# Perceiver block with a mixture of experts: high gate and up weights multiply high and low rows side by side in 416 columns

## Chip, cores and metric

One core of one Trainium2 chip. The metric is the device time of one execution in microseconds (us), the median of several runs.

## What is computed

The reference takes x (16 x 64 x 512) through three residual parts: a masked cross-attention, a self-attention with 16 heads, and a routed feed-forward part. The last is what matters here:

```python
large = _moe(x, Wg, Wu, Wd, cw_large)      # 32 experts, 512 -> 192 -> 512
small = _moe(x, cWg, cWu, cWd, cw_small)   # 16 experts of a pair each, 512 -> 128 -> 512
return (large + SMALL_SCALE * small).reshape(B, S, H)
...
g = jnp.einsum('th,ehi->eti', x2d, Wg)
u = jnp.einsum('th,ehi->eti', x2d, Wu)
a = jax.nn.silu(g) * u * cw.T[:, :, None]
return jnp.einsum('eti,eih->th', a, Wd)
```

Each of the 1024 tokens goes to 4 of the 32 large experts. All is float32.

## The kernel before

Stage one (0 to about 260 us) runs over 8 tiles of 128 tokens: both attentions, the third norm, the router, and lists of the tokens of each expert in DRAM. The change doesn't touch it.

Stage two runs over the 32 experts in order, two of them (a pair, the even one first) sharing one small expert. Up to 208 tokens of an expert (`CAP`) are taken at once. Products with float32 accuracy are made of three matmuls on rounded numbers (`F32R`): each operand is split into a high part, rounded by ACT, and a low part, the remainder, subtracted by DVE. high x high, low weight x high row and high weight x low row are added up in PSUM (`PARTS`). The order of the work is written out by hand, one list per engine (`step` of each engine), and semaphores (`sg`) join them. Every engine works strictly in the order of its list. For expert x (`x.e`), with x+1 the next:

- POOL gathers the rows of x+3 and adds the scaled outputs of x-1 to the result in DRAM. SP loads weights: those of x+2 once `gu_lo(x)` is through, the down weights of x+1 once `d_lo(x-1)` is.
- PE: `turn_rows(x+1)` transposes the gathered rows into `rows_ps`, which is all of the two-bank tile `tpair` (L900, L901). `gate_up(x)` (L926) makes three stripes of 128 outputs, each 4 chunks x 3 parts of 208 columns, the first two side by side in bank `xb`, the third in the first bank of `pair`; it waits for `mul_done`, the two products of x-1. `down(x-1)` (L964) has one block of 8 matmuls of 512 columns, or two where an expert has over 128 tokens. After an even x comes `pair_gate_up(x)` (L938): the small expert for both experts of the pair, 24 matmuls of 416 columns.
- ACT: `rows_hi(x+1)` (L1117) rounds the transposed rows, `gu_hi(x+1)` (L1121, and L1124 for an even x+1) the weights. Then silu of x in three pieces of 64 partitions (L1128 to L1130), `d_hi(x)` (L1148, L1151), `a_hi(x)` (L1156) and the first block of y of x-1 (L1166). After an even x also the pair's silu (L1141) and its rounding (L1160).
- DVE: `rows_lo(x+1)`, `gu_lo(x+1)` (both L1458, as all remainders), `multiply(x)` with two products (L1474, L1477), `d_lo(x)`, `a_lo(x)` (L1497, L1458), the second block of y (L1508), and after an even x the pair's product (L1483) and remainder.

After expert 31 a block `c` takes what an expert has over 208 tokens, without the split.

Of the kernel before, what the change touches and what calls it, by code (L numbers as in the profile page):

```python
# [48 lines left out]
def perceiver_moe(nc, x, ctx_in, mask, w_q, w_k, w_v, w_o, gate_w, Wg, Wu, Wd, cWg, cWu, cWd, out):  # L49
# [32 lines left out]
    with ExitStack() as stack:  # L82
# [6 lines left out]
        def flat(t):  # L89
            return t[:, :, :].rearrange("p a b -> p (a b)")  # L90
# [131 lines left out]
        xT = [sb(f"xT_{part}", [P, NC, 2, CAP], F32R) for part in ("hi", "lo")]  # L222
# [463 lines left out]
        def _(pe):  # L686
# [205 lines left out]
            for n, c in (("xT_full", 1), ("gu_done", 2), ("pair_gu_done", 1), ("y0_full", 1), ("y1_full", 1)):  # L892
                pe.sem_inc(sg[n], c * CREDIT)

            def turn_rows(x):

                pe.wait_ge(gathered[x.par], (x.half + 1) * (2 * DMA))
                pe.wait_ge(sg["xlo_done"], x.e + CREDIT)
                for c in range(NC):
                    nc.tensor.transpose(rows_ps[:, c, 0:P], xg[x.par][:, 0, c * P:(c + 1) * P], ident[:, :])  # L900
                    last = nc.tensor.transpose(rows_ps[:, c, P:CAP], xg[x.par][0:CAP2, 1, c * P:(c + 1) * P],  # L901
                                               ident[0:CAP2, 0:CAP2])
                last.then_inc(sg["xT_full"], 1)
# [9 lines left out]
            def gate_up(x):  # L913
                pe.wait_ge(sg["xlo_done"], x.e + 1 + CREDIT)
                pe.wait_ge(sg["wlo_done"], x.e + 1 + CREDIT)
                w = gu[x.par]

                parts = [[lambda p, c, s=s: w[p][:, c, s * P:(s + 1) * P] for s in range(2)],
                         [lambda p, c: w[p][:, c, 2 * P:3 * P]]]
                for j, group in enumerate(parts):  # L920
                    pe.wait_ge(sg["mul_done"], x.e * 2 + (j + 1 + 2 * CREDIT - 2))
                    for s, lhsT in enumerate(group):
                        dst = g_bank[j][:, s * CAP:(s + 1) * CAP]
                        for c in range(NC):
                            for n, (pw, px) in enumerate(PARTS):
                                last = nc.tensor.matmul(dst, lhsT(pw, c), xT[px][:, c, x.par, :],  # L926
                                                        start=(c == 0 and n == 0), stop=(c == NC - 1 and n == 2))
                    last.then_inc(sg["gu_done"], 1)

            def pair_gate_up(x):  # L930

                pe.wait_ge(sg["xlo_done"], x.e + 2 + CREDIT)
                pe.wait_ge(sg["pair_mul_done"], x.half + CREDIT)
                cw = cgu[x.pair_par]
                for s in range(2):
                    for c in range(NC):
                        for n, (pw, px) in enumerate(PARTS):
                            last = nc.tensor.matmul(pair_bank[s], cw[pw][:, s, c, :],  # L938
                                                    xT[px][:, c, :, :].rearrange("p a n -> p (a n)"),
                                                    start=(c == 0 and n == 0), stop=(c == NC - 1 and n == 2))  # L940
                last.then_inc(sg["pair_gu_done"], 1)
# [80 lines left out]
        def _(act):  # L1022
# [90 lines left out]
            def rows_hi(x):  # L1113
                act.wait_ge(sg["xT_full"], x.e + 1 + CREDIT)
                act.wait_ge(sg["gu_done"], (x.e - 1 + CREDIT) * 2)
                act.wait_ge(sg["pair_gu_done"], x.half + CREDIT)
                copy(xT[0][:, :, x.par, :], rows_ps[:, :, 0:CAP]).then_inc(sg["xhi_done"], 1)  # L1117
# [9 lines left out]
            def silu_large(n):  # L1127
                nc.scalar.activation(act_g[F2:P, 1, 0:n], g_bank[0][0:F2, 0:n], ACT.Silu)  # L1128
                nc.scalar.activation(act_g[0:F2, 0, 0:n], g_bank[0][F2:P, 0:n], ACT.Silu)
                return nc.scalar.activation(act_g[F2:P, 0, 0:n], g_bank[0][0:F2, n:2 * n], ACT.Silu)  # L1130

            def silu(x):

                act.wait_ge(sg["gu_done"], (x.e + CREDIT) * 2 + 1)
                act.wait_ge(sg["mul_done"], (x.e + CREDIT) * 2)
                silu_large(CAP).then_inc(sg["silu_done"], 1)
# [49 lines left out]
            def block_c(k):  # L1186
                act.wait_ge(sv["c_gu_done"], k + 1)
                silu_large(P)
# [8 lines left out]
        def _(dve):  # L1197
# [273 lines left out]
            def multiply(x):  # L1471
                dve.wait_ge(sg["alo_done"], x.e + CREDIT)
                dve.wait_ge(sg["silu_done"], x.e + 1 + CREDIT)
                v.tensor_tensor(act_a[F2:P, 1, :], act_g[F2:P, 1, :], g_bank[0][F2:P, CAP:2 * CAP],  # L1474
                                ALU.mult).then_inc(sg["mul_done"], 1)
                dve.wait_ge(sg["gu_done"], (x.e + CREDIT) * 2 + 2)
                v.tensor_tensor(act_a[:, 0, :], act_g[:, 0, :], g_bank[1][:, 0:CAP], ALU.mult).then_inc(  # L1477
# [108 lines left out]
```

## Time and profile before

| what | us |
|---|---|
| median of 3 runs | 625.52 (622.18 to 627.97) |
| the profiled execution | 623.12 |
| its span, first to last instruction | 621.2 |
| PE matmul busy in the span | 562.0 (90%) |
| DVE busy | 409.8 (66%) |
| ACT busy | 293.1 (47%) |
| POOL busy | 252.1 (41%) |

PE is TensorE, DVE VectorE, ACT ScalarE, POOL GpSimd, SP SyncE. Instructions of PE overlap in their records: the start of the next one tells what one costs, not its duration. Buffers are reused under their first names: `wqT`, `wkT` are raw gate and up weights, `woT` the small expert's, `wvT` raw down weights, `probs_buf` the activations, `ctx_sb` gathered rows and outputs. "bank" is any single PSUM bank.

### The profile page before, as it was taken

The numbers are of one execution on the slowest core, as the hardware profiler recorded it, in microseconds if no ns is written. First come the engines' busy times: TensorE is split into PE (matmuls) and PEld (weight loads), VectorE is DVE, ScalarE is ACT, GpSimd is POOL, SyncE is SP. The second block draws the span as 40 slices with busy tenths as digits, with TensorE's granted clock in tenths as the row PEclk, the third lists the DMA queues.
The fourth block names the chain that finished last, engine by engine and source line by source line (L and its number), as shares of the span: only waits on it lengthen the run. The fifth ranks groups of instructions, "written<-read, shape, count | busy, mean of one in ns | idle before, by whom it ended". The sixth has DMA issues, their size and how long they took to land.

```text
span 621.2 us, 13927 instructions
## 1 busy us (share of the span) xinstructions
PE 562.0 (90%) x4762; PEld 482.8 (78%) x4763; DVE 409.8 (66%) x818; ACT 293.1 (47%) x487; POOL 252.1 (41%) x211
## 2 busy tenths in 40 slices
PE   7799999999999995129999999999999999999992
PEld 6485877868687673129999999999899988999880
DVE  2336566767677667656887568657877688775731
ACT  2333333323242311217667457656776666865530
POOL 5000012122121212542466646475756566556342
PEclk9899999999999999559999999999999999999997
DMA  7910220303121000646887997898788998889642
GB/s 233 264 41 26 98 93 32 121 3 120 47 73 51 2 35 18 203 123 175 227 210 208 221 272 187 203 224 251 194 231 205 235 236 225 220 198 247 157 85 27
DMA packets 94961, 93.56 MB, mean 151 GB/s; under 512 B 30589, under 2 KB 64381, under 8 KB 94928
## 3 DMA queue, kind: packets, MB, share of 16 engines
q1 hardware_dynamic: 81232, 76.26, 42.1%
q0 software_dynamic: 13696, 16.85, 14.1%
q8 instruction: 21, 0.34, 0.2%
q14 instruction: 12, 0.10, 0.1%
HBM read 85.66 MB, written 18.40 MB: 168 GB/s over the span
## 4 chain that ended last, share of the span: by engine, by line
PE 74%; DMA 8%; DVE 6%; issue 4%; ACT 4%; POOL 2%; SPq 0%; ACTq 0%; POOLq 0%; DVEq 0%
PE bank L964 12%; PE bank L926 11%; PE bank L757 9%; PE bank L726 6%; PE tpair L699 6%; PE bank L938 5%; PE pair L938 5%; PE pair L926 5%; PE bank L787 4%; DMA out_dram<-ctx_sb,back 3%; PE bank L749 2%; PE pair L776 2%; PE bank L740 2%; DMA xn<-in_L_attn_w_k_dram 2%; PE tpair L900 2%
## 5 line engine op out<-in xcount | busy, mean ns | idle before, releaser
L633 POOL DMA_INDIRECT out_dram<-ctx_sb,back x64 | 125.5, 1961 | 115.2 <-DMA out_dram<-ctx_sb,back 56.1
L620 POOL DMA_INDIRECT ctx_sb<-xn_scratch,idx x64 | 69.9, 1092 | 34.2 <-issue 26.0
L543 POOL TENSOR_TENSOR rstd<-vare,neghalf 128x1 f32<-128x1 f32 x24 | 13.4, 558 | 160.4 <-DVE vare L1217 160.1
L926 PE MATMUL bank<-xT_hi,gu_hi 128*128 128x208 f32 x256 | 73.0, 285 | 4.3 <-DVE probs_buf L1474 4.3
L926 PE MATMUL bank<-xT_hi,gu_lo 128*128 128x208 f32 x256 | 70.8, 277 | 0.0
L926 PE MATMUL bank<-xT_lo,gu_hi 128*128 128x208 f32 x256 | 70.7, 276 | 0.0
L926 PEld LDWEIGHTS bank<-xT_hi,gu_hi 128*128 128x128 f32 x256 | 49.7, 194 | 5.2 <-DVE probs_buf L1474 4.2
L594 POOL DMA_INDIRECT list_scratch<-entry,slot x32 | 33.0, 1030 | 48.5 <-DVE slot L1348 25.8
L926 PEld LDWEIGHTS bank<-xT_lo,gu_hi 128*128 128x128 f32 x256 | 49.7, 194 | 0.0
L926 PEld LDWEIGHTS bank<-xT_hi,gu_lo 128*128 128x128 f32 x256 | 49.7, 194 | 0.0
L900 PE MATMUL tpair<-ident,ctx_sb 128*128 128x128 f32 x128 | 27.7, 283 | 20.3 <-DMA ctx_sb<-xn_scratch,idx 20.3
L1458 DVE TENSOR_TENSOR gu_lo<-wqT,gu_hi 128x1536 fp32r<-128x1536 f32 x16 | 28.1, 1759 | 19.6 <-ACT cgu_hi L1124 19.4
L1458 DVE TENSOR_TENSOR dn_lo<-wvT,dn_hi 128x1024 fp32r<-128x1024 f32 x32 | 39.1, 1222 | 1.2 <-ACT cdn_hi L1151 0.7
L1141 ACT ACTIVATE probs_buf<-pair 128x416 f32<-128x416 f32 x16 | 8.3, 517 | 66.5 <-PE bank L938 66.5
L964 PE MATMUL bank<-dn_hi,aT_hi 128*128 128x512 f32 x98 | 39.0, 398 | 0.6 <-DVE aT_lo L1458 0.6
L1458 DVE TENSOR_TENSOR xT_lo<-tpair,xT_hi 128x832 fp32r<-128x832 f32 x32 | 32.6, 1020 | 9.1 <-ACT xT_hi L1117 9.1
L964 PE MATMUL bank<-dn_lo,aT_hi 128*128 128x512 f32 x98 | 38.4, 392 | 0.0
L1483 DVE SCALAR_TENSOR_TENSOR probs_buf<-probs_buf,bank 128x416 f32<-128x416 f32 x16 | 9.4, 588 | 43.3 <-ACT probs_buf L1141 43.3
L1117 ACT CAST xT_hi<-tpair 128x832 fp32r<-128x832 f32 x32 | 27.1, 847 | 19.6 <-PE tpair L901 19.4
L900 PEld LDWEIGHTS tpair<-ident,ctx_sb 128*128 128x128 f32 x128 | 18.7, 146 | 21.6 <-issue 17.1
L926 PE MATMUL pair<-xT_hi,gu_hi 128*128 128x208 f32 x128 | 35.1, 274 | 0.0
L926 PE MATMUL pair<-xT_hi,gu_lo 128*128 128x208 f32 x128 | 35.1, 274 | 0.0
(229 smaller groups left out, 1566.5 us busy)
## 6 DMA issues: line engine op xcount, KB each, us to landing
wvT<-in_L_ffn_Wd_dram SPq DMA_DIRECT2D x33, 256.0 KB, 5.2
wvT<-in_L_ffn_Wd_dram SPq DMA_DIRECT2D x66, 128.0 KB, 5.9
ctx_sb<-in_ctx_dram SPq DMA_DIRECT2D x8, 1024.0 KB, 5.3
wqT<-in_L_ffn_Wg_dram SPq DMA_DIRECT2D x17, 384.0 KB, 3.7
wqT<-in_L_ffn_Wu_dram SPq DMA_DIRECT2D x17, 384.0 KB, 5.6
wkT<-in_L_ffn_Wg_dram SPq DMA_DIRECT2D x16, 384.0 KB
wkT<-in_L_ffn_Wu_dram SPq DMA_DIRECT2D x16, 384.0 KB
woT<-in_L_ffn_cWg_dram SPq DMA_DIRECT2D x17, 256.0 KB, 5.0
```

What stands on the lines that cost most here:

```text
L594: nc.gpsimd.indirect_dma_start(list_dram, bass.IndirectOffsetOnAxis(ap=slot[:, x.par, k:k + 1], axis=0), entry[:, x.par, k, :], None).then ...
L620: return nc.gpsimd.indirect_dma_start(dst, None, xn_dram, bass.IndirectOffsetOnAxis(ap=at, axis=0), bounds_check=B * S - 1, oob_is_err=False)
L633: return nc.gpsimd.indirect_dma_start(of, bass.IndirectOffsetOnAxis(ap=at, axis=0), src, None, bounds_check=B * S - 1, oob_is_err=False, c ...
L699: last = nc.tensor.transpose(dst, src, ident[0:size, 0:size])
L726: last = nc.tensor.matmul(dst, lhsT[:, c, :], rhs[:, c, :], start=(c == 0), stop=(c == NC - 1))
L757: last = nc.tensor.matmul(dst[:, ec * P:(ec + 1) * P], wT[w][:, dc, ec * P:(ec + 1) * P], xn2T[:, dc, :], start=(dc == 0), stop=(dc == NC ...
L900: nc.tensor.transpose(rows_ps[:, c, 0:P], xg[x.par][:, 0, c * P:(c + 1) * P], ident[:, :])
L926: last = nc.tensor.matmul(dst, lhsT(pw, c), xT[px][:, c, x.par, :], start=(c == 0 and n == 0), stop=(c == NC - 1 and n == 2))
L938: last = nc.tensor.matmul(pair_bank[s], cw[pw][:, s, c, :], xT[px][:, c, :, :].rearrange("p a n -> p (a n)"), start=(c == 0 and n == 0), s ...
L964: last = nc.tensor.matmul(y_bank[blk][:, :], lhsT, rhs, start=(n == 0), stop=(n == len(terms) - 1))
L1117: copy(xT[0][:, :, x.par, :], rows_ps[:, :, 0:CAP]).then_inc(sg["xhi_done"], 1)
L1458: return v.tensor_tensor(dst_of(parts[1]), src, plain(dst_of(parts[0])), ALU.subtract)
```

## The change

The high and low parts of the transposed rows now lie side by side in one tile `xT_both`, 416 numbers a chunk. One matmul multiplies the high weights with both at once: its first 208 columns get high x high, its last 208 get high weight x low row. A second one of 208 columns adds low weight x high row to the first half. Each stripe fills 416 columns and takes a bank of its own; the third bank is `tp[1]`, the second half of `tpair`. The halves of each bank are added afterwards: ACT copies the second half to SBUF (`g_low`, in `qT`, `kT`, `v_sb`, free by then), DVE adds the first half from PSUM (`g_sum`), and silu and the products read the sums. New semaphores: `low_done` counts copies, `sum_done` sums. PE waits in `gate_up(x)` before the third stripe for `rows_lo(x+1)` (`xlo_done`), since `tp[1]` holds the rows of x+1, and before `turn_rows(x+2)` for the third sum of x. The first two stripes wait for sums of x-1 in place of `mul_done`. In the diff, lines of "..." are left out.

```diff
--- before.py
+++ after.py
@@ -219,7 +219,8 @@
-        xT = [sb(f"xT_{part}", [P, NC, 2, CAP], F32R) for part in ("hi", "lo")]
+        xT_both = sb("xT_both", [P, NC, 2, 2, CAP], F32R)
+        xT = [xT_both[:, :, :, part, :] for part in range(2)]
...
         xg = [ctx_sb[:, n, 0:2, :] for n in range(2)]
@@ -230,9 +231,12 @@
         back = [sb(f"back{n}", [P, 2, 2], I32) for n in range(4)]
         rows_ps = tpair[:, :, :].rearrange("p a b -> p (a b)").rearrange("p (c n) -> p c n", c=NC)
         g_bank = [xb, pair[:, 0, :], pair[:, 1, :]]
+        part_bank = [xb, pair[:, 0, :], tp[1]]
+        g_sum = [flat(qT)[:, 0:CAP], flat(kT)[:, 0:CAP], v_sb[:, 0:CAP]]
+        g_low = [flat(qT)[:, CAP:2 * CAP], flat(kT)[:, CAP:2 * CAP], v_sb[:, CAP:2 * CAP]]
         pair_bank = [pair[:, 1, 0:2 * CAP], vl[:, 0:2 * CAP]]
         y_bank = [qo, ko]
...
@@ -889,13 +893,15 @@
             ranks(end)
 
 
-            for n, c in (("xT_full", 1), ("gu_done", 2), ("pair_gu_done", 1), ("y0_full", 1), ("y1_full", 1)):
+            for n, c in (("xT_full", 1), ("gu_done", 3), ("pair_gu_done", 1), ("y0_full", 1), ("y1_full", 1)):
                 pe.sem_inc(sg[n], c * CREDIT)
 
             def turn_rows(x):
 
                 pe.wait_ge(gathered[x.par], (x.half + 1) * (2 * DMA))
                 pe.wait_ge(sg["xlo_done"], x.e + CREDIT)
+                if x.ahead(-2) is not None:
+                    pe.wait_ge(sg["sum_done"], (x.e - 1) * 3)
                 for c in range(NC):
                     nc.tensor.transpose(rows_ps[:, c, 0:P], xg[x.par][:, 0, c * P:(c + 1) * P], ident[:, :])
                     last = nc.tensor.transpose(rows_ps[:, c, P:CAP], xg[x.par][0:CAP2, 1, c * P:(c + 1) * P],
@@ -915,16 +921,21 @@
                 pe.wait_ge(sg["wlo_done"], x.e + 1 + CREDIT)
                 w = gu[x.par]
 
-                parts = [[lambda p, c, s=s: w[p][:, c, s * P:(s + 1) * P] for s in range(2)],
-                         [lambda p, c: w[p][:, c, 2 * P:3 * P]]]
-                for j, group in enumerate(parts):
-                    pe.wait_ge(sg["mul_done"], x.e * 2 + (j + 1 + 2 * CREDIT - 2))
-                    for s, lhsT in enumerate(group):
-                        dst = g_bank[j][:, s * CAP:(s + 1) * CAP]
-                        for c in range(NC):
-                            for n, (pw, px) in enumerate(PARTS):
-                                last = nc.tensor.matmul(dst, lhsT(pw, c), xT[px][:, c, x.par, :],
-                                                        start=(c == 0 and n == 0), stop=(c == NC - 1 and n == 2))
+                for j, dst in enumerate(part_bank):
+                    if j < 2:
+                        if x.ahead(-1) is not None:
+                            pe.wait_ge(sg["sum_done"], x.e * 3 - 2 + j)
+                    elif x.ahead(1) is not None:
+                        pe.wait_ge(sg["xlo_done"], x.e + 2 + CREDIT)
+                    else:
+                        pe.wait_ge(sg["sum_done"], x.e * 3)
+                    for c in range(NC):
+                        lhsT = [w[p][:, c, j * P:(j + 1) * P] for p in range(2)]
+                        nc.tensor.matmul(dst[:, 0:2 * CAP], lhsT[0],
+                                         xT_both[:, c, x.par, :, :].rearrange("p a n -> p (a n)"),
+                                         start=(c == 0), stop=False)
+                        last = nc.tensor.matmul(dst[:, 0:CAP], lhsT[1], xT[0][:, c, x.par, :],
+                                                start=False, stop=(c == NC - 1))
                     last.then_inc(sg["gu_done"], 1)
 
             def pair_gate_up(x):
@@ -936,7 +947,7 @@
                     for c in range(NC):
                         for n, (pw, px) in enumerate(PARTS):
                             last = nc.tensor.matmul(pair_bank[s], cw[pw][:, s, c, :],
-                                                    xT[px][:, c, :, :].rearrange("p a n -> p (a n)"),
+                                                    xT[px][:, c, :, :],
                                                     start=(c == 0 and n == 0), stop=(c == NC - 1 and n == 2))
                 last.then_inc(sg["pair_gu_done"], 1)
 
@@ -1112,7 +1123,7 @@
 
             def rows_hi(x):
                 act.wait_ge(sg["xT_full"], x.e + 1 + CREDIT)
-                act.wait_ge(sg["gu_done"], (x.e - 1 + CREDIT) * 2)
+                act.wait_ge(sg["gu_done"], (x.e - 1 + CREDIT) * 3)
                 act.wait_ge(sg["pair_gu_done"], x.half + CREDIT)
                 copy(xT[0][:, :, x.par, :], rows_ps[:, :, 0:CAP]).then_inc(sg["xhi_done"], 1)
 
@@ -1124,16 +1135,21 @@
                     last = copy(cgu[x.pair_par][0][:, :, :, :], raw_c)
                 last.then_inc(sg["whi_done"], 1)
 
-            def silu_large(n):
-                nc.scalar.activation(act_g[F2:P, 1, 0:n], g_bank[0][0:F2, 0:n], ACT.Silu)
-                nc.scalar.activation(act_g[0:F2, 0, 0:n], g_bank[0][F2:P, 0:n], ACT.Silu)
-                return nc.scalar.activation(act_g[F2:P, 0, 0:n], g_bank[0][0:F2, n:2 * n], ACT.Silu)
+            def silu_large(n, first, second):
+                nc.scalar.activation(act_g[F2:P, 1, 0:n], first[0:F2, 0:n], ACT.Silu)
+                nc.scalar.activation(act_g[0:F2, 0, 0:n], first[F2:P, 0:n], ACT.Silu)
+                return nc.scalar.activation(act_g[F2:P, 0, 0:n], second[0:F2, 0:n], ACT.Silu)
 
             def silu(x):
 
-                act.wait_ge(sg["gu_done"], (x.e + CREDIT) * 2 + 1)
+                if x.ahead(-1) is not None:
+                    act.wait_ge(sg["sum_done"], x.e * 3)
+                for j in range(3):
+                    act.wait_ge(sg["gu_done"], (x.e + CREDIT) * 3 + j + 1)
+                    copy(g_low[j], part_bank[j][:, CAP:2 * CAP]).then_inc(sg["low_done"], 1)
+                act.wait_ge(sg["sum_done"], x.e * 3 + 2)
                 act.wait_ge(sg["mul_done"], (x.e + CREDIT) * 2)
-                silu_large(CAP).then_inc(sg["silu_done"], 1)
+                silu_large(CAP, g_sum[0], g_sum[1]).then_inc(sg["silu_done"], 1)
 
             def pair_silu(x):
                 act.wait_ge(sg["pair_gu_done"], x.half + 1 + CREDIT)
@@ -1185,7 +1201,7 @@
             act.wait_ge(pads_zero, 1)
             def block_c(k):
                 act.wait_ge(sv["c_gu_done"], k + 1)
-                silu_large(P)
+                silu_large(P, g_bank[0], g_bank[0][:, P:2 * P])
                 nc.scalar.activation(act_g[:, 2, 0:P], g_bank[2][:, 0:P], ACT.Silu).then_inc(sv["c_silu_done"], 1)
 
             experts(act, step)
@@ -1470,11 +1486,15 @@
 
             def multiply(x):
                 dve.wait_ge(sg["alo_done"], x.e + CREDIT)
+                dve.wait_ge(sg["mul_done"], (x.e + CREDIT) * 2)
+                for j in range(3):
+                    dve.wait_ge(sg["low_done"], x.e * 3 + j + 1)
+                    v.tensor_tensor(g_sum[j], part_bank[j][:, 0:CAP], g_low[j], ALU.add).then_inc(sg["sum_done"], 1)
                 dve.wait_ge(sg["silu_done"], x.e + 1 + CREDIT)
-                v.tensor_tensor(act_a[F2:P, 1, :], act_g[F2:P, 1, :], g_bank[0][F2:P, CAP:2 * CAP],
+                dve.wait_ge(sg["sum_done"], x.e * 3 + 3)
+                v.tensor_tensor(act_a[F2:P, 1, :], act_g[F2:P, 1, :], g_sum[1][F2:P, :],
                                 ALU.mult).then_inc(sg["mul_done"], 1)
-                dve.wait_ge(sg["gu_done"], (x.e + CREDIT) * 2 + 2)
-                v.tensor_tensor(act_a[:, 0, :], act_g[:, 0, :], g_bank[1][:, 0:CAP], ALU.mult).then_inc(
+                v.tensor_tensor(act_a[:, 0, :], act_g[:, 0, :], g_sum[2], ALU.mult).then_inc(
                     sg["mul_done"], 1)
 
             def pair_multiply(x):
```

**PE**, the step of an odd expert in the loop: transposes of the next expert's rows, then the stripes of `gate_up` ("bank" is `xb`, "pair" its first bank, "tpair" `tp[1]`). Before:

```order
L900 MATMUL tpair<-ident,ctx_sb 128x128 [waits xlo_done]
L901 MATMUL tpair<-ident,ctx_sb 128x80
...
L926 MATMUL bank<-xT_hi,gu_hi 128x208 [waits mul_done]
L926 MATMUL bank<-xT_hi,gu_lo 128x208
L926 MATMUL bank<-xT_lo,gu_hi 128x208
...
L926 MATMUL pair<-xT_hi,gu_hi 128x208 [waits mul_done]
L926 MATMUL pair<-xT_hi,gu_lo 128x208
L926 MATMUL pair<-xT_lo,gu_hi 128x208
```

After:

```order
L906 MATMUL tpair<-ident,ctx_sb 128x128 [waits sum_done]
L907 MATMUL tpair<-ident,ctx_sb 128x80
...
L934 MATMUL bank<-xT_both,gu_hi 128x416 [waits sum_done]
L937 MATMUL bank<-xT_both,gu_lo 128x208
...
L934 MATMUL pair<-xT_both,gu_hi 128x416 [waits sum_done]
L937 MATMUL pair<-xT_both,gu_lo 128x208
...
L934 MATMUL tpair<-xT_both,gu_hi 128x416 [waits xlo_done]
L937 MATMUL tpair<-xT_both,gu_lo 128x208
```

The first stripes of the two were 24 matmuls before (the next row shown is the first of the third stripe). Now each stripe has 4 pairs of matmuls in its own bank, the transposes wait for a sum, and the third stripe for `xlo_done`.

**ACT**, the same step, from rounding the next rows on (`qT`, `kT`, `v_sb` hold the low halves and the sums). Before:

```order
L1117 CAST xT_hi<-tpair 128x4x208 [waits pair_gu_done]
...
L1121 CAST gu_hi<-wqT 128x1536 [waits gu_loaded0]
L1124 CAST cgu_hi<-woT 128x1024 [waits c_loaded]
...
L1128 ACTIVATE probs_buf<-bank 64x208 [waits mul_done,gu_done]
L1129 ACTIVATE probs_buf<-bank 64x208
L1130 ACTIVATE probs_buf<-bank 64x208
...
L1148 CAST dn_hi<-wvT 128x1024 [waits y1_full,y0_full]
```

After:

```order
L1128 CAST xT_both<-tpair 128x4x208 [waits pair_gu_done]
...
L1132 CAST gu_hi<-wqT 128x1536 [waits gu_loaded0]
L1135 CAST cgu_hi<-woT 128x1024 [waits c_loaded]
...
L1149 COPY qT<-bank 128x208 [waits gu_done]
...
L1149 COPY kT<-pair 128x208 [waits gu_done]
...
L1149 COPY v_sb<-tpair 128x208 [waits gu_done]
...
L1151 REGISTER_ALU [waits sum_done]
L1139 ACTIVATE probs_buf<-qT 64x208 [waits mul_done]
L1140 ACTIVATE probs_buf<-qT 64x208
L1141 ACTIVATE probs_buf<-kT 64x208
...
L1164 CAST dn_hi<-wvT 128x1024 [waits y1_full,y0_full]
```

Three copies stand ahead of silu, and silu and the rounding of the down weights now stand behind a wait for DVE's sums.

**DVE**, the same step, from the remainder of the next rows on. Before:

```order
L1458 TENSOR_TENSOR xT_lo<-tpair,xT_hi 128x4x208 [waits xhi_done]
L1458 TENSOR_TENSOR gu_lo<-wqT,gu_hi 128x1536 [waits whi_done]
L1458 TENSOR_TENSOR cgu_lo<-woT,cgu_hi 128x1024
...
L1474 TENSOR_TENSOR probs_buf<-probs_buf,bank 64x208 [waits silu_done]
...
L1477 TENSOR_TENSOR probs_buf<-probs_buf,pair 128x208 [waits gu_done]
L1458 TENSOR_TENSOR dn_lo<-wvT,dn_hi 128x1024 [waits dhi_done]
```

After:

```order
L1474 TENSOR_TENSOR xT_both<-tpair,xT_both 128x4x208 [waits xhi_done]
L1474 TENSOR_TENSOR gu_lo<-wqT,gu_hi 128x1536 [waits whi_done]
L1474 TENSOR_TENSOR cgu_lo<-woT,cgu_hi 128x1024
...
L1492 TENSOR_TENSOR qT<-bank,qT 128x208 [waits low_done]
...
L1492 TENSOR_TENSOR kT<-pair,kT 128x208 [waits low_done]
...
L1492 TENSOR_TENSOR v_sb<-tpair,v_sb 128x208 [waits low_done]
...
L1495 TENSOR_TENSOR probs_buf<-probs_buf,kT 64x208 [waits sum_done,silu_done]
L1497 TENSOR_TENSOR probs_buf<-probs_buf,v_sb 128x208
L1474 TENSOR_TENSOR dn_lo<-wvT,dn_hi 128x1024 [waits dhi_done]
```

The three sums stand where the products stood, behind the remainders of the next expert's rows and weights, and the products follow them.

## Rows read from the trace of the kernel before

**Rows 1.** Busy time of each engine in two stretches, by windows.

```profile
288.35:590.03 301.68, 297.41 (x2049) 278.73 (x2048) 224.38 (x300) 198.86 (x300) 178.00 (x115) 1.00 0.85 217
250.00:270.00 20.00, 1.75 (x10) 1.54 (x9) 15.43 (x51) 2.86 (x4) 8.42 (x9) 0.50 0.51 145
```

The columns are: stretch, us, busy us of PE, PEld, DVE, ACT, POOL (instructions), granted clock, DMA share, GB/s.

**Rows 2.** Waits of PE from 270 to 610 us: total, times, longest.

```profile
PE bank L926 <- DVE probs_buf L1474: 4.3, 5, 1.0
```

**Rows 3.** Chain of work, pieces of PE: start us, us, what, instructions.

```profile
417.57 3.69 PE bank L964 x16
...
421.99 2.71 PE bank L926 x24
424.70 1.34 PE pair L926 x12
426.04 1.86 PE bank L964 x8
427.89 2.25 PE pair L938 x12
430.15 2.27 PE bank L938 x12
...
440.61 2.93 PE bank L926 x24
```

**Rows 4.** Timeline of ACT from 432 us: start, us, instruction.

```profile
432.44 0.52 ACT L1141 ACTIVATE probs_buf<-pair 128x416 f32<-128x416 f32 x1 [3.67 <-PE bank L938]
433.62 0.54 ACT L1160 CAST aTc_hi<-probs_buf 128x416 fp32r<-128x416 f32 x1 [0.66 <-DVE probs_buf L1483]
434.06 0.85 ACT L1117 CAST xT_hi<-tpair 128x832 fp32r<-128x832 f32 x1
434.80 1.48 ACT L1121 CAST gu_hi<-wqT 128x1536 fp32r<-128x1536 f32 x1
436.18 1.05 ACT L1124 CAST cgu_hi<-woT 128x1024 fp32r<-128x1024 f32 x1
437.25 0.34 ACT L1128 ACTIVATE probs_buf<-bank 64x208 f32<-64x208 f32 x1
...
438.31 1.05 ACT L1148 CAST dn_hi<-wvT 128x1024 fp32r<-128x1024 f32 x1
441.00 0.54 ACT L1156 CAST aT_hi<-probs_buf 128x416 fp32r<-128x416 f32 x1 [1.63 <-DVE probs_buf L1477]
441.44 0.68 ACT L1166 ACTIVATE ctx_sb<-bank,back 128x512 f32<-128x512 f32 x1
```

**Rows 5.** Timeline of DVE in the same stretch.

```profile
432.99 0.59 DVE L1483 SCALAR_TENSOR_TENSOR probs_buf<-probs_buf,bank 128x416 f32<-128x416 f32 x1 [2.26 <-ACT probs_buf L1141]
...
434.94 1.02 DVE L1458 TENSOR_TENSOR xT_lo<-tpair,xT_hi 128x832 fp32r<-128x832 f32 x1 [0.16 <-ACT xT_hi L1117]
437.26 1.76 DVE L1458 TENSOR_TENSOR gu_lo<-wqT,gu_hi 128x1536 fp32r<-128x1536 f32 x1 [1.29 <-ACT cgu_hi L1124]
438.94 1.22 DVE L1458 TENSOR_TENSOR cgu_lo<-woT,cgu_hi 128x1024 fp32r<-128x1024 f32 x1
440.18 0.38 DVE L1474 TENSOR_TENSOR probs_buf<-probs_buf,bank 64x208 f32<-64x208 f32 x1
440.59 0.37 DVE L1477 TENSOR_TENSOR probs_buf<-probs_buf,pair 128x208 f32<-128x208 f32 x1
440.88 1.22 DVE L1458 TENSOR_TENSOR dn_lo<-wvT,dn_hi 128x1024 fp32r<-128x1024 f32 x1
442.13 0.37 DVE L1497 TENSOR_TENSOR aT_hi<-probs_buf,aT_hi 64x208 fp32r<-64x208 f32 x1
442.51 0.38 DVE L1458 TENSOR_TENSOR aT_lo<-probs_buf,aT_hi 128x208 fp32r<-128x208 f32 x1
442.81 0.74 DVE L1508 TENSOR_SCALAR ctx_sb<-bank,back 128x512 f32<-128x512 f32 x1
```

**Rows 6.** Timeline of PE, first matmul of the last `down`.

```profile
597.10 0.50 PE L964 MATMUL bank<-dn_hi,aT_hi 128*128 128x512 f32 x1 [0.62 <-DVE aT_lo L1458]
```

More of the change, by code:

```diff
@@ L232, in perceiver_moe @@
         g_bank = [xb, pair[:, 0, :], pair[:, 1, :]]
+        part_bank = [xb, pair[:, 0, :], tp[1]]
+        g_sum = [flat(qT)[:, 0:CAP], flat(kT)[:, 0:CAP], v_sb[:, 0:CAP]]
+        g_low = [flat(qT)[:, CAP:2 * CAP], flat(kT)[:, CAP:2 * CAP], v_sb[:, CAP:2 * CAP]]
         pair_bank = [pair[:, 1, 0:2 * CAP], vl[:, 0:2 * CAP]]
         y_bank = [qo, ko]
-        names_b = ("xT_full xhi_done xlo_done whi_done wlo_done gu_done silu_done mul_done dhi_done dlo_done ahi_done "
+        names_b = ("sum_done low_done xT_full xhi_done xlo_done whi_done wlo_done gu_done silu_done mul_done dhi_done dlo_done ahi_done "
                    "alo_done y0_full y1_full y0_done y1_done pair_gu_done pair_silu_done pair_mul_done pair_ahi_done "
```

## The prediction

> **What bounds the kernel now.** I read the profile in this order. First the busy time by stretch: from the first pair's last matmul to the last pair's gate matmuls (288.35 to 590.03 us) PE is busy 297.4 of 301.7 us at a granted clock of 1.00, DVE 224.4 and ACT 198.9 [rows 1]. So the expert stage, 48% of the span, is PE's. Second the waits of PE there: only 4.3 us in five waits, all of them for the first product of DVE (L1474) [rows 2]. Third the chain of PE pieces [rows 3]. A piece "L926 x24" and one "L926 x12" are `gate_up`, "L964" is `down` (x16 two blocks of tokens, x8 one), the two "L938 x12" are `pair_gate_up`, and the gap from 417.57 + 3.69 = 421.26 to 421.99 is `turn_rows`. Per-piece costs: `turn_rows` 0.73, `gate_up` 2.71 + 1.34 = 4.05, `down` 3.69 or 1.86, `pair_gate_up` 4.52 us. A pair with two double downs is 2 x (0.73 + 4.05 + 3.69) + 4.52 = 21.5 us, with nothing between the pieces. Last, what ACT and DVE do from the end of one `pair_gate_up` (432.42) on [rows 4, 5]. They are not PE-bound there: ACT and DVE hand work to each other without a pause, and the first product of expert 15 starts at 440.18, and PE, whose down had one block only, starts at 440.61 [rows 3, 5]. With one block in `down` the ACT/DVE chain is thus already the longer one, with two blocks it has about 1 us to spare. That is all the slack the change can use.
>
> **Part 1, the matmuls.** Removed per expert: 36 of 208 columns at 2.71/24 = 0.113 us, 4.05 us. Added: 12 of 416 columns and 12 of 208. The 416 form stands in `pair_gate_up`, 2.25/12 = 0.188 us [rows 3]. Sum 12 x (0.188 + 0.113) = 3.61 us, 1.20 us for each of the three banks: 0.44 us less per expert, 14 us over 32 experts if PE stays the bound. Bounds: by the rate of the 512-column form of `down`, 3.69/16 = 0.231, 416 columns are 0.187, the low end; the high end is two of 208, 0.226, which leaves no gain (12 x 0.339 = 4.07).
>
> The rows show 0.113 us for 208 columns and 0.188 for 416, so doubling the columns adds 0.075. The Trainium skill, "TensorE: Matmul & The Clock Gate", section "Back-to-back issue gap", has an isolated matmul cost its columns over 2.4 GHz plus 2.5 ns, and says that in a stream the weight load counts too. By the isolated formula the new mix would be 12 x (0.176 + 0.089) = 3.18 us, 28 us saved in all. The trace disagrees at 208 columns, and I use its numbers.
>
> **Part 2, the halves.** ACT gets three copies 128x208 per expert: 64x208 from PSUM is 0.34 us and 128x416 is 0.52 [rows 4], so 0.35 each (0.30 to 0.45). DVE gets three adds of one PSUM and one SBUF operand, the form of the second product: 0.37 us, next start 0.41 later [rows 5] (0.30 to 0.45). Silu now reads SBUF: 0.34 to 0.36 as before (0.25 at the least). These 1.05 and 1.2 us per expert are small, and by busy time both engines have room [rows 1]. What counts is where they stand: silu now waits for two sums, and the sums stand on DVE behind `rows_lo` and `gu_lo` of the next expert.
>
> **Part 3, two new waits of PE.** The third stripe goes into `tp[1]`, half of the tile that `turn_rows` fills. So (a) the third stripe of expert x waits for `rows_lo(x+1)`, and (b) `turn_rows(x+2)` waits for all three sums of x. Behind either wait stands everything of PE. I walk one pair on the clock of [rows 3 to 5]; zero is 432.25, where the next transposes of PE start, and L names are those of before.
>
> ACT and DVE up to the pair's second weight remainder keep their times: `rows_hi` 434.06 to 434.91, `rows_lo` 434.94 to 435.96, `gu_hi` and its pair part to 437.23, `gu_lo` and its pair part on DVE 437.26 to 440.16.
> - Expert 15: PE transposes 0.73, two stripes 2.40: 435.4. Wait (a) until 435.96 + 0.05 = 436.0: 0.6 us. Third stripe to 437.2, `down(14)`, one block, to 439.1 (two: 440.9).
> - The ACT copies run 437.25 to 438.3, hidden. The DVE sums start at 440.18, 440.59, 441.00, the last ends at 441.38. Wait (b) until 441.43: 2.4 us, or 0.5 after a double down.
> - ACT: silu waits for the second sum, 441.00 to 442.06, `d_hi` (1.05) to 443.13, `a_hi` to 443.57, its y 443.47 to 444.15, `rows_hi(17)` to 444.90. Before, silu and `d_hi` were over at 439.36.
> - DVE: products to 442.87, `d_lo` waits for `d_hi` and ends at 444.38, `a_lo` 445.17, y 445.83, `rows_lo(17)` 446.77.
> - PE: transposes 442.16, two stripes of expert 16 to 444.6. Wait (a) until 446.82: 2.2 us. Third stripe 448.02, `down(15)` 449.88 (one block) or 451.71, `pair_gate_up` 4.52: 454.4 or 456.2.
>
> So a pair takes 22.15 us when the odd expert's down has one block and 24.0 with two; the even expert's down is hidden behind wait (b). Between 288.35 and 590.03 there are 15 pairs; among the odd experts 1 to 29 six have two blocks (5, 7, 9, 11, 27, 29 by the x16 pieces). 9 x 22.15 + 6 x 24.0 = 343.4 against 301.7 [rows 1]: **+41.7 us**. The matmul gain is in this already; only the third stripe of the even expert lies on the path.
>
> **Edges.** After the last `pair_gate_up` (590.03) the last down started at 597.10 [rows 6], 7.1 later. Now: the pair's silu, product and rounding 1.9, the low copy of the third stripe waits for PE and ends at 4.15, silu 5.2, `d_hi` 6.25, `d_lo` 7.5, `a_lo` 8.3: +1.2. The first expert saves its 0.4 with nothing in its way: -0.4. From the last down on the kernel is unchanged.
>
> Sum: 41.7 + 1.2 - 0.4 = +42.5 us on the profiled execution of 623.1 us: 665.6. The median of the runs is 2.4 above it, so 668.
>
> **Transfers.** Loads of weights start by `wlo_done` and `dlo_done` of DVE and get 11.5 us a step for what now takes 10; POOL's adds likewise. I cost them at nothing.
>
> **Bounds of the sum.** The path of a pair holds two adds and three silu instructions. At the low ends that is 2 x 0.10 + 3 x 0.09 = 0.47 us less in each of 15 pairs, -7; at the high ends +2. PE stops three times a pair; its first piece after a stop is 2.93 instead of 2.71 us [rows 3], of which later starts show 0.03: 45 stops x 0.03 to 0.22 is +1 to +10.
>
> **Rivals.**
> 1. *The waits are hidden (other side).* The ACT engine is idle 3.67 us before the pair's silu [rows 4], longer still after a double down. If rounding the next rows ran in that time, third stripe and transposes would never wait, PE would stay the bound, and the time would be 625.5 - 14 = 611. It decides at 0.9 us of new waiting per pair, the gain of two experts. Against: `rows_hi(x+1)` needs `turn_rows(x+1)`, which PE does only after `pair_gate_up`, and ACT's idle time lies before it; the walk has 5.2 us of waits. Chance 3%; another 2% for something in between, within 1%.
> 2. *Only the ACT/DVE loop binds.* If the even expert's wait (a) is hidden in pairs with a double down, all pairs take the loop's 22.15: 15 x 22.15 = 332.3, +30.6, with the edges 657. For: after a double down ACT starts the pair with nothing left over. Against: `rows_lo(17)` stands behind nine DVE instructions that begin with the sums. Chance 15%.
> 3. *416 columns cost two of 208.* Only the third stripe of the even expert is on the path: 4 x 0.038 x 15 = +2, 670. Chance 5%.
> 4. *The clock falls in the stops.* It was 0.50 (1.2 GHz) while PE was busy 1.75 of 20 us, and 1.00 in the expert stage [rows 1]. If third stripe, down and `pair_gate_up` ran at half clock in all pairs, 1.2 + 1.9 + 4.5 = 7.6 us more each: 780. Against: PE stays busy some 17 of 22 us with no stop over 2.5. Chance 4%. The Trainium skill, "TensorE: Matmul & The Clock Gate", section "Why this matters for your kernels", warns that idle gaps between bursts of matmuls bring the clock back to half; whether stops of some 2 us do so, no row of the expert stage shows.
>
> **How the numbers follow.** Forecast 71%, 668 us, alone 658 to 680. Range 650 to 682: low end rival 2 with the cheap adds, high end the sum with dear adds and restarts (+12) and rival 3. A measurement of this kernel can tell about 1% from no change. Faster 3%, same 2%, slower 95%.
>
> **What would show it.** In the profile after: matmul groups of 0.30 us per two; PE waiting in every step for `xT_both` of DVE (some 0.6 and 2.2 us alternately) before the third stripe, and for the third sum before odd transposes (0.5 or 2.4); ACT waiting for the second sum before silu; PE busy near 82% in the stage at clock 1.00; pairs of 22.2 and 24 us. Wrong if PE shows no waits for `rows_lo`, if pairs stay at 19 to 21.5, or if the clock shows 0.5 between stops.

## The result

The changed kernel takes 683.5 us (median of 4 runs, 680.9 to 688.5), the kernel before 626.8 beside it: ratio 1.094 (1.089 to 1.099), 57 us slower. One of the four runs of the kernel before (636.2) was a slow one and is left out of the ratio. The direction and the places of the waits came as forecast; 668 was 15 us too low.

From the page of the changed kernel, its span and busy line:

```profile
span 682.6 us, 13575 instructions
...
PE 576.9 (85%) x4378; PEld 484.4 (71%) x4379; DVE 439.6 (64%) x914; ACT 316.8 (46%) x583; POOL 261.1 (38%) x211
```

Its busy time in stretches (columns as in [rows 1]); the first stretch is the one between the first and the last pair, the next two are a third stripe with the down behind it, the first at full clock, the second with the clock falling in it; the last two are PE's stop before the second of these and a piece of the work behind the stop:

```profile
288.52:650.33 361.81, 312.31 (x1689) 280.17 (x1688) 254.84 (x394) 221.02 (x392) 187.97 (x115) 0.94 0.71 182
450.23:453.36 3.13, 3.13 (x17) 2.80 (x17) 2.45 (x4) 1.15 (x4) 3.02 (x1) 1.00 0.37 89
472.34:477.07 4.73, 4.73 (x16) 4.12 (x17) 3.30 (x6) 2.38 (x5) 4.31 (x2) 0.64 0.73 162
470.10:472.30 2.20, 0.00 (x0) 0.00 (x0) 2.19 (x5) 2.16 (x4) 0.00 (x0) 1.00 1.01 370
473.30:476.00 2.70, 2.70 (x9) 2.38 (x9) 1.60 (x4) 1.34 (x4) 2.40 (x2) 0.50 0.47 79
```

The 15 pairs take 361.8 us where they took 301.7 [rows 1]. PE was idle 4 us there and is now idle 50. It is also busy longer, 312 against 297 us, with less work, and its mean clock is 0.94. The waits of PE, against one row of 4.3 us [rows 2]:

```profile
PE tpair L934 <- DVE xT_both L1474: 42.3, 30, 2.3
PE tpair L906 <- DVE v_sb L1492: 7.2, 5, 1.8
```

The first is wait (a), 30 times, the second wait (b), 5 times (four of 1.7 to 1.8 us and one of 0.16). Now one pair, to be laid beside the walk of the prediction. PE's `pair_gate_up` was over at 457.84 (the next transposes' start). ACT from there, as in [rows 4]:

```profile
458.04 0.52 ACT L1157 ACTIVATE probs_buf<-pair 128x416 f32<-128x416 f32 x1 [1.75 <-PE bank L949]
...
463.17 0.35 ACT L1149 COPY v_sb<-tpair 128x208 f32<-128x208 f32 x1
466.43 0.38 ACT L1139 ACTIVATE probs_buf<-qT 64x208 f32<-64x208 f32 x1 [2.91 <-DVE kT L1492]
...
467.20 0.38 ACT L1141 ACTIVATE probs_buf<-kT 64x208 f32<-64x208 f32 x1
467.60 1.05 ACT L1164 CAST dn_hi<-wvT 128x1024 fp32r<-128x1024 f32 x1
...
469.58 0.84 ACT L1128 CAST xT_both<-tpair 128x832 fp32r<-128x832 f32 x1
```

DVE, as in [rows 5], and the third stripe and down of PE that follow:

```profile
464.53 1.22 DVE L1474 TENSOR_TENSOR cgu_lo<-woT,cgu_hi 128x1024 fp32r<-128x1024 f32 x1
465.66 0.37 DVE L1492 TENSOR_TENSOR qT<-bank,qT 128x208 f32<-128x208 f32 x1
465.95 0.36 DVE L1492 TENSOR_TENSOR kT<-pair,kT 128x208 f32<-128x208 f32 x1
466.23 0.37 DVE L1492 TENSOR_TENSOR v_sb<-tpair,v_sb 128x208 f32<-128x208 f32 x1
467.61 0.37 DVE L1495 TENSOR_TENSOR probs_buf<-probs_buf,kT 64x208 f32<-64x208 f32 x1 [1.02 <-ACT probs_buf L1141]
...
468.68 1.22 DVE L1474 TENSOR_TENSOR dn_lo<-wvT,dn_hi 128x1024 fp32r<-128x1024 f32 x1 [0.29 <-ACT dn_hi L1164]
...
471.28 1.01 DVE L1474 TENSOR_TENSOR xT_both<-tpair,xT_both 128x832 fp32r<-128x832 f32 x1
```

```profile
472.34 0.45 PE L934 MATMUL tpair<-xT_both,gu_hi 128*128 128x416 f32 x1 [2.31 <-DVE xT_both L1474]
472.64 0.27 PE L937 MATMUL tpair<-xT_both,gu_lo 128*128 128x208 f32 x1
...
473.26 0.59 PE L934 MATMUL tpair<-xT_both,gu_hi 128*128 128x416 f32 x1
...
473.82 0.59 PE L934 MATMUL tpair<-xT_both,gu_hi 128*128 128x416 f32 x1
...
474.38 0.67 PE L975 MATMUL bank<-dn_hi,aT_hi 128*128 128x512 f32 x1
```

The reader sees the walk come true: the third sum ends 8.8 us after the pair's end (forecast 9.1), silu 9.7 (9.8), the row remainder 14.45 (14.5), and PE goes on at 14.5 after a stop of 2.3. Then comes what was not in the sum: two matmuls start 0.56 us after the two before (473.26, 473.82) instead of 0.30. In the earlier pair at full clock they stand like this:

```profile
450.91 0.37 PE L934 MATMUL tpair<-xT_both,gu_hi 128*128 128x416 f32 x1
451.12 0.26 PE L937 MATMUL tpair<-xT_both,gu_lo 128*128 128x208 f32 x1
451.22 0.37 PE L934 MATMUL tpair<-xT_both,gu_hi 128*128 128x416 f32 x1
```

TensorE's clock fell from 2.4 to 1.2 GHz after the stop: the granted clock is 1.00 while PE stands (470.10 to 472.30) and 0.50 once it works again (473.30 to 476.00). Fourteen of the 15 even experts 2 to 30 have a stop of 2.3 us, and in ten of them this happens (third stripes at 304.85, 328.56, 352.53 and the seven from 472.34 to 615.45). There the third stripe takes 1.69 to 2.13 us instead of 1.29, and the down behind it 2.6 to 3.0 instead of 1.84 (4.7 to 4.8 instead of 3.68 with two blocks): 16.0 us together, 1.6 each time. Behind the stops of 0.4 to 0.6 us of the odd experts 3 to 29 it never fell. It fell once more in the first pair, after a stop of 2.25 us before the third stripe of expert 1 (294.11); the transposes behind that still waited 0.16 us for the third sum, so at least most of this fall cost nothing.

### The profile page after: what moved, and what is told of

The parts are those of the page before. It is cut to its first block, busy times and chain, and to the rows that moved or that the text cites. A ratio compares the mean times of both kernels' runs of the same rounds, so it can differ in the third digit from the quotient of the medians.

```text
span 682.6 us, 13575 instructions
## 1 busy us (share of the span) xinstructions
PE 576.9 (85%) x4378; PEld 484.4 (71%) x4379; DVE 439.6 (64%) x914; ACT 316.8 (46%) x583; POOL 261.1 (38%) x211
## 4 chain that ended last, share of the span: by engine, by line
PE 53%; DVE 14%; ACT 11%; issue 10%; DMA 7%; POOL 2%; SPq 1%; ACTq 1%; DVEq 1%; POOLq 0%
PE bank L975 8%; PE bank L761 8%; PE bank L730 5%; PE tpair L703 5%; PE bank L949 5%; PE pair L949 5%; PE bank L791 4%; PE tpair L934 4%; ACT dn_hi L1164 3%; DVE xT_both L1474 2%; DVE cgu_lo L1474 2%; PE bank L753 2%; PE pair L780 2%; ACT cgu_hi L1135 2%; PE bank L744 2%
## 5 line engine op out<-in xcount | busy, mean ns | idle before, releaser
L934 PE MATMUL tpair<-xT_both,gu_hi 128*128 128x416 f32 x128 | 48.9, 427 | 42.3 <-DVE xT_both L1474 42.3
L934 PE MATMUL bank<-xT_both,gu_hi 128*128 128x416 f32 x128 | 44.4, 395 | 0.0
L906 PEld LDWEIGHTS tpair<-ident,ctx_sb 128*128 128x128 f32 x128 | 18.8, 147 | 33.4 <-issue 19.0
L934 PE MATMUL pair<-xT_both,gu_hi 128*128 128x416 f32 x128 | 41.6, 375 | 0.0
L1474 DVE TENSOR_TENSOR gu_lo<-wqT,gu_hi 128x1536 fp32r<-128x1536 f32 x16 | 28.2, 1762 | 19.6 <-ACT cgu_hi L1135 19.4
L1474 DVE TENSOR_TENSOR xT_both<-tpair,xT_both 128x832 fp32r<-128x832 f32 x32 | 32.6, 1019 | 9.0 <-ACT xT_both L1128 8.8
L949 PE MATMUL bank<-xT_both,cgu_hi 128*128 128x416 f32 x128 | 36.9, 349 | 0.0
L949 PE MATMUL pair<-xT_both,cgu_hi 128*128 128x416 f32 x128 | 36.9, 349 | 0.0
L937 PE MATMUL tpair<-xT_both,gu_lo 128*128 128x208 f32 x128 | 36.4, 284 | 0.0
L1128 ACT CAST xT_both<-tpair 128x832 fp32r<-128x832 f32 x32 | 27.1, 847 | 19.2 <-PE tpair L907 19.0
L1164 ACT CAST dn_hi<-wvT 128x1024 fp32r<-128x1024 f32 x32 | 33.6, 1049 | 0.8
L937 PE MATMUL bank<-xT_both,gu_lo 128*128 128x208 f32 x128 | 33.9, 264 | 0.0
```

The source lines that it names most:

```text
L934: nc.tensor.matmul(dst[:, 0:2 * CAP], lhsT[0], xT_both[:, c, x.par, :, :].rearrange("p a n -> p (a n)"), start=(c == 0), stop=False)
L937: last = nc.tensor.matmul(dst[:, 0:CAP], lhsT[1], xT[0][:, c, x.par, :], start=False, stop=(c == NC - 1))
L949: last = nc.tensor.matmul(pair_bank[s], cw[pw][:, s, c, :], xT[px][:, c, :, :], start=(c == 0 and n == 0), stop=(c == NC - 1 and n == 2))
L1164: last = copy(dn[x.par][0][:, :, :], raw_d[x.par])
L1474: return v.tensor_tensor(dst_of(parts[1]), src, plain(dst_of(parts[0])), ALU.subtract)
```

## The experiments

Theory A: the 15 pairs have the length of the walk, set by ACT and DVE, and the rest is the clock. The rivals are in the expectations. Two series, each beside the kernel before (627.4 and 625.0 us).

### The stop filled: clock_held

```diff
                 for j, dst in enumerate(part_bank):
+                    if j == 2 and x.par == 0:
+                        pe.wait_ge(sg["pair_silu_done"], x.half + CREDIT)
+                        for _ in range(18):
+                            nc.tensor.matmul(pair[:, 1, 2 * CAP:512], w[0][:, 0, 0:P],
+                                             xT[0][:, 0, x.par, 0:512 - 2 * CAP], start=True, stop=True)
```

> The changed kernel, with 18 matmuls of 96 columns without use put into the stop before the third stripe of every even expert (they write columns of a bank that nobody reads). Theory A (the 15 pairs have the length of the walk, and the rest of the loss is TensorE's clock, which falls to 1.2 GHz after the 2.3 us stop in 10 of them): the granted clock in the expert stage is 1.00 instead of 0.94, the third stripe after the stop takes 1.29 us in every pair, and the time falls from 683 by some 16 to 664 to 671, though PE does more work. Theory B (the rest is in waits, not in the clock): 683 or a little more.

Measured 673.0 us (671.3 to 675.1), ratio 1.072 (1.068 to 1.076), against 1.094 without the fill: the way of theory A, 2 us above its range. Two stretches of the same length, first the changed kernel, then this one:

```profile
300.00:600.00 300.00, 258.50 (x1406) 232.30 (x1405) 212.61 (x330) 185.41 (x328) 163.06 (x100) 0.95 0.73 189
```

```profile
300.00:600.00 300.00, 282.66 (x1701) 259.61 (x1702) 219.55 (x340) 194.20 (x343) 171.46 (x102) 0.99 0.77 195
```

PE does 288 matmuls of no use (18 in each of 16 experts), and the expert stage is shorter. The clock is 0.99 instead of 0.95, and the 15 pairs take 346.8 us (295.37 to 642.13) instead of 361.8: 23.9 to 24.1 with a double down of the odd expert, 22.1 to 22.3 without, but for the first (23.95) and one more (23.3). That is the walk, forecast 24.0 and 22.15, 343.4 in all. The whole time falls by 10.5 us and not by 15. In this profile the first pair was over 6.9 us later: the first transposes of the stage started 3.9 later (276.55 instead of 272.67), and the first expert, which has no stop to fill, took 3.0 longer, 2.2 of them for the 18 matmuls. The edit doesn't touch what stands ahead of the stage; in the profiles of the ten kernels its start lies anywhere from 271.9 (the kernel before) to 276.6.

### The third stripe in a bank of its own: own_bank, with either wait put back

```diff
-        part_bank = [xb, pair[:, 0, :], tp[1]]
+        part_bank = [xb, pair[:, 0, :], pair[:, 1, :]]
...
-                if x.ahead(-2) is not None:
-                    pe.wait_ge(sg["sum_done"], (x.e - 1) * 3)
...
-                    elif x.ahead(1) is not None:
-                        pe.wait_ge(sg["xlo_done"], x.e + 2 + CREDIT)
                     else:
-                        pe.wait_ge(sg["sum_done"], x.e * 3)
+                        if x.ahead(-1) is not None:
+                            pe.wait_ge(sg["sum_done"], x.e * 3)
+                        pe.wait_ge(sg["pair_silu_done"], x.half + x.par + CREDIT)
...
                 pe.wait_ge(sg["pair_mul_done"], x.half + CREDIT)
+                pe.wait_ge(sg["sum_done"], x.e * 3 + 3)
```

> The changed kernel with the third stripe in the second bank of `pair` instead of half of `tpair`, so that neither wait (a) nor wait (b) is needed; PE waits for the pair's silu and, before pair_gate_up, for the third sum. Theory A (ACT and DVE in their order are a loop of some 22.2 us a pair by themselves, as silu stands behind the sums and the sums behind the next weights): only about 10 us of the 42 go, and a part of the clock loss: 656 to 664, pairs near 22.2 us, PE now waiting before down and pair_gate_up. Theory C (the shared bank's two waits are the loss): PE is the bound again, 611 to 620.

663.3 us (661.9 to 665.2), ratio 1.057 (1.053 to 1.060), within theory A's range: both waits are gone and 36 us of the loss stay. PE's waits:

```profile
PE pair L948 <- DVE v_sb L1491: 19.6, 16, 2.0
PE bank L974 <- DVE aT_lo L1473: 11.9, 15, 2.4
PE bank L932 <- DVE qT L1491: 6.8, 5, 1.8
```

They moved: PE now waits for DVE ahead of `pair_gate_up`, of down and of the first stripe. The wait before `pair_gate_up` is one that this layout itself asks for, since `pair_gate_up` writes the bank of the third stripe; a bank that nothing else uses was not tried. Nine pairs take 21.7 to 22.4 us and six 23.2 to 23.7; in these six `pair_gate_up` takes 6.2 us instead of 4.65, with the clock fallen in it (0.50 from 332.5 to 335.0 in the first). The granted clock is 0.96 between 300 and 600 us. So the two waits on the shared bank were not most of the loss (theory C falls); where the clock holds, what ACT and DVE do in their order takes 22 us a pair.

The two waits apart, in the third stripe `if x.ahead(1) is not None: pe.wait_ge(sg["xlo_done"], x.e + 2 + CREDIT)` for (a), the removed lines of `turn_rows` for (b):

> own_bank plus wait (a) alone: the third stripe waits for the next expert's row remainder, which its bank doesn't need. Theory A, now with the clock: wait (a) of the even experts (2.2 us a pair) is what the shared bank costs beside the loop, and it is the stop after which the clock falls: back to 680 to 686, pairs of 22.2 and 24 us plus 1.6 where the clock falls. Rival: wait (b) or the bank itself costs it: 663 as own_bank.

> own_bank plus wait (b) alone: the transposes wait for the third sum of the expert before. Theory A: in own_bank PE waits for DVE a little later anyway, before the first stripe, down or pair_gate_up, so the wait costs nothing: 660 to 667. Rival (wait (b) is a cost of its own, 2.4 us in each pair with a single down): 675 to 685.

Wait (a): 687.9 us (686.4 to 689.8), ratio 1.099 (1.096 to 1.103), the changed kernel's whole loss and 2 us above the range expected. Wait (b): 662.5 (660.6 to 665.0), ratio 1.059 (1.055 to 1.063), the same as own_bank within the intervals and as theory A expected. PE's waits of the first:

```profile
PE pair L934 <- DVE xT_both L1475: 50.8, 30, 3.6
```

Wait (b) cost nothing although PE stood in it 22.5 us, since that time was taken from the waits behind it. Its granted clock between 300 and 600 us is 0.94, below own_bank's 0.96, with the time the same: there a lower clock cost nothing that shows.

```profile
PE tpair L906 <- DVE v_sb L1493: 22.5, 15, 3.1
PE pair L950 <- DVE v_sb L1493: 10.2, 8, 1.8
PE bank L976 <- DVE aT_lo L1475: 2.4, 1, 2.4
```

### One half of the change at a time: matmuls_only, sums_only

Both on top of own_bank. The first drops the copies and sums and lets silu and the products read the first halves in PSUM, with `mul_done` as in the kernel before; its output leaves out high weight x low row. PE waits for `mul_done` before `pair_gate_up` too, since the third stripe has the same bank:

```diff
-                for j in range(3):
-                    act.wait_ge(sg["gu_done"], (x.e + CREDIT) * 3 + j + 1)
-                    copy(g_low[j], part_bank[j][:, CAP:2 * CAP]).then_inc(sg["low_done"], 1)
-                act.wait_ge(sg["sum_done"], x.e * 3 + 2)
+                act.wait_ge(sg["gu_done"], (x.e + CREDIT) * 3 + 2)
...
-                silu_large(CAP, g_sum[0], g_sum[1]).then_inc(sg["silu_done"], 1)
+                silu_large(CAP, part_bank[0], part_bank[1]).then_inc(sg["silu_done"], 1)
```

> As own_bank, but the low halves are neither copied nor added: the output leaves out high weight x low row. ACT and DVE do what they did in the kernel before, PE has the new matmuls. Theory A: the ACT/DVE chain of the kernel before is already as long as PE's work in pairs with single downs, so of the 14 us of matmul time only some 4 are seen: 620 to 624. Theory D (PE alone bounds the stage): 611 to 613.

The second puts the old matmuls back, all in the first half of each bank, and keeps copies and sums. As both halves are now the same numbers, DVE takes their maximum in place of the sum:

```diff
-                        nc.tensor.matmul(dst[:, 0:2 * CAP], lhsT[0],
-                                         xT_both[:, c, x.par, :, :].rearrange("p a n -> p (a n)"),
-                                         start=(c == 0), stop=False)
-                        last = nc.tensor.matmul(dst[:, 0:CAP], lhsT[1], xT[0][:, c, x.par, :],
-                                                start=False, stop=(c == NC - 1))
+                        for n, (pw, px) in enumerate(PARTS):
+                            last = nc.tensor.matmul(dst[:, 0:CAP], lhsT[pw], xT[px][:, c, x.par, :],
+                                                    start=(c == 0 and n == 0), stop=(c == NC - 1 and n == 2))
...
-                    copy(g_low[j], part_bank[j][:, CAP:2 * CAP]).then_inc(sg["low_done"], 1)
+                    copy(g_low[j], part_bank[j][:, 0:CAP]).then_inc(sg["low_done"], 1)
...
-                    v.tensor_tensor(g_sum[j], part_bank[j][:, 0:CAP], g_low[j], ALU.add).then_inc(sg["sum_done"], 1)
+                    v.tensor_tensor(g_sum[j], part_bank[j][:, 0:CAP], g_low[j], ALU.max).then_inc(sg["sum_done"], 1)
```

> As own_bank, but with the 36 matmuls of 208 columns of the kernel before, all in the first half of each bank; ACT copies that half and DVE takes the maximum of the two equal halves, so the copies and sums are there with their waits and the matmul gain is not. Theory A: the sums and the order they stand in cost +33 us on the kernel before by themselves: 655 to 663, the same as own_bank, since PE is not the bound in either. Theory E (copies and sums are hidden beside PE): 626 to 630.

Matmuls alone: 624.0 us (620.4 to 628.3, 10 runs), ratio 0.996 (0.993 to 0.999), 3 us faster where PE was given 14 us less work. Sums alone: 665.4 (662.6 to 668.4), ratio 1.062 (1.058 to 1.067), 38 us slower, the same as own_bank with the cheaper matmuls within 2 us. The first is at the edge of theory A's range, the second 2 us above it. PE's waits in the first, for the products of DVE:

```profile
PE bank L930 <- DVE probs_buf L1482: 6.6, 5, 1.4
PE pair L946 <- DVE probs_buf L1485: 5.8, 10, 0.9
```

The matmul gain is nearly gone even without any sums, and the sums alone make a loss of own_bank's size. The pairs show where the gain went. The five in which both downs are double fall from 21.4 to 20.5 us, the whole 0.9 us of two experts: there PE was the bound. The other ten gain nothing (18.8 to 20.7 us before, 19.4 to 20.3 now), as the ACT/DVE chain is as long as PE's work there already. A part of that is this layout's: four pairs rise from about 18.9 to about 19.5, and the 5.8 us of waits before `pair_gate_up` have no counterpart in the kernel before.

### The same sums earlier: sums_early, sums_early_tp

On top of own_bank, DVE's list is written in another order (and `gu_lo` of an even expert no longer waits for the pair's weights):

```diff
                 if x.ahead(1) is not None:
                     rows_lo(x.ahead(1))
+                if x.first_of_pair:
+                    sums(x)
+                if x.ahead(1) is not None:
                     gu_lo(x.ahead(1))
+                if not x.first_of_pair:
+                    sums(x)
+                    if x.ahead(1) is not None:
+                        cgu_lo(x.ahead(1))
                 multiply(x)
```

> own_bank, and on DVE the three sums moved ahead: for an even expert directly behind the next rows' remainder, for an odd one between the remainder of the next gate and up weights and that of the pair's small expert, whose wait is split off. Theory A (the loss is where the sums stand): ACT gets its sums 1.8 (even) and 1.2 us (odd) earlier, the loop falls below PE's own work, and part of the 14 us of matmul time is left: 614 to 622, below the kernel before. Rival (three copies and three sums are too much work wherever they stand, or the clock falls at the stops left): 640 or more.

617.6 us (615.2 to 619.1, 6 runs), ratio 0.988 (0.985 to 0.990), as theory A expected: by the ratios 43 us less than own_bank for the same instructions in another order and one wait less, and 7 us faster than the kernel before. DVE in an odd expert's step; the sums stand at 436.08 to 437.01, ahead of the pair's weights, which stood ahead of them at 464.53 in the changed kernel:

```profile
434.40 1.76 DVE L1474 TENSOR_TENSOR gu_lo<-wqT,gu_hi 128x1536 fp32r<-128x1536 f32 x1 [0.35 <-ACT gu_hi L1131]
436.08 0.37 DVE L1498 TENSOR_TENSOR qT<-bank,qT 128x208 f32<-128x208 f32 x1
...
436.64 0.37 DVE L1498 TENSOR_TENSOR v_sb<-pair,v_sb 128x208 f32<-128x208 f32 x1
436.92 1.22 DVE L1474 TENSOR_TENSOR cgu_lo<-woT,cgu_hi 128x1024 fp32r<-128x1024 f32 x1
438.17 0.37 DVE L1503 TENSOR_TENSOR probs_buf<-probs_buf,kT 64x208 f32<-64x208 f32 x1
```

ACT's wait for the second sum, in own_bank and here:

```profile
ACT probs_buf L1138 <- DVE kT L1491: 75.7, 30, 2.9
```

```profile
ACT probs_buf L1139 <- DVE kT L1498: 16.4, 26, 0.8
```

The pairs take 18.1 to 20.6 us, the clock is 1.00 between 300 and 600 us. A part of the 43 us may come from the wait that `gu_lo` no longer has. In own_bank it stood there 1.3 us in each of 15 pairs, here 0.3 to 0.4 for its own weights (5.2 us together):

```profile
DVE gu_lo L1473 <- ACT cgu_hi L1134: 19.4, 15, 1.3
```

No run has the split wait without the new order. The kernel before has the same 1.3 us wait [rows 5], so how much it would gain by the split alone, and how much of the 7 us is the matmuls', stays open.

> The same early sums, but with the third stripe in half of `tpair` and both waits, as in the changed kernel. Theory A: wait (a) stays some 1.9 us in the even experts, since row rounding still stands behind silu, d_hi and a_hi: about +12 us on the kernel before, and up to 15 more where the clock falls: 638 to 653. Rival (order alone is the loss): 614 to 622 as sums_early.

642.5 us (640.8 to 646.7), ratio 1.027 (1.023 to 1.030), inside the range of theory A, but not by its sum. With the shared bank PE again waits for the next rows:

```profile
PE tpair L934 <- DVE xT_both L1475: 21.7, 30, 2.3
```

Theory A had 1.9 us of wait (a) in every even expert. It was 0.3 to 0.4 in ten of the 15 and 1.7 to 1.8 in five, and the clock fell after three of these five. Most pairs are 1.4 us longer than in sums_early with 0.8 us of waits. That the time fell in the range is luck.

So the shared bank costs 25 us with early sums and about 20 with late ones (683.5 against 663.3, clock included): a cost of its own, and neither bank nor order is the whole loss.

## Why the forecast was wrong by 15 us

- **What bounds the kernel.** Right: PE with two blocks in both downs, the ACT/DVE chain otherwise, and no more than about 1 us to spare. The pairs of matmuls_only fit it, and sums_only shows what copies and sums in the chain cost.
- **Part 1, matmuls.** 0.30 us for a pair of them was forecast and is measured (450.91 to 451.22). The prediction had only one stripe a pair on the path; even without the sums matmuls_only is only 3 us faster, not 14.
- **Part 2, copies and sums.** 0.35 and 0.37 us, as forecast; the sums start 0.29 apart instead of 0.41, silu from SBUF takes 0.38 instead of 0.34. The two nearly cancel in the walk.
- **Part 3, waits.** (a) 0.6 and 2.2 us forecast, 0.4 to 0.6 and 2.3 measured, but for the first pair, whose odd expert waited 2.25. (b) 2.4 forecast behind single downs and 0.5 behind double ones; measured 1.7 to 1.8 (0.16 in the first pair) and none, so this size was off. Pairs of 22.15 and 24.0 us came out at 22.3 and 24.0 wherever the clock held. The sum for 15 pairs, 343.4 us, is 3.4 under clock_held, of which the first pair (23.95 where the walk has 22.15) and one other are 3.0; the walk had no first pair of its own. Behind the last pair the last down started after 8.5 us (8.3 forecast). PE was busy 86% of the stage, not 82%.
- **The step that failed: the clock.** The sum took the granted clock as 1.00 behind every stop, a term put at nothing. That it falls was rival 4, at 4%, set aside with the words "PE stays busy some 17 of 22 us with no stop over 2.5", and it had one price only, every pair at half clock until its end (780 us). The runs show a case in between that the list lacked: after the stop of 2.3 us the clock falls in ten pairs and is back before the down ends, for 16.0 us. They are 16.0 of the 18.4 us by which the 15 pairs exceed the forecast, and clock_held takes 15.0 of them away. The range ended at 682 because it had no term for it. A clock of 0.5 between stops was one of the prediction's own signs of being wrong, and it showed.
- **Rival 2** (ACT and DVE alone, 657) is what own_bank measures: 663, with 1.5 us of fallen clock in each of six pairs. As a description of the changed kernel it was wrong, since wait (a) of the even experts was not hidden. Rivals 1 and 3 fell.
- The rule of the Trainium skill, "TensorE: Matmul & The Clock Gate", section "Why this matters for your kernels", that idle gaps between bursts bring the clock back to half, was quoted with rival 4 and given its 4%. The page speaks of longer gaps than these; here the clock fell to half after ten of fourteen stops of 2.3 us, and the measurement decides.
- Open: whether the ACT/DVE loop of 22 us would stand with a third bank that nothing else uses, what the split wait of sums_early is worth alone, and why the clock fell in these ten pairs and not in the four in a row from 378.11 to 450.23, whose stops are 2.3 us too.

## What to carry to other kernels

A bound engine with one microsecond of cover is not a bound engine alone: before giving it less work, walk the chain of the engines that feed it, since work moved to them counts by the place in their lists where it stands. Copies and adds behind the next weights cost 38 us; the same ones with the adds further ahead and one wait split, together with the cheaper matmuls, left a kernel 7 us faster than before. And where a change leaves TensorE standing for about 2 us in a loop, price the matmuls behind each stop at either clock, stop by stop, not the whole stage at once.

## What was not expected

Useless matmuls in a stop made the kernel faster (683.5 to 673.0 us), by keeping the granted clock at 0.99 instead of 0.94. Independent adds of 128x208 on DVE with one operand in PSUM started 0.29 us apart though each is recorded with 0.37.
